# A vision tower on one core: the next image's cast ahead of the attention's roots, and the denominators ahead of the norm's affine

## The chip, the cores and the metric

The kernel runs on one core of one Trainium2 chip. The metric is the device time of one execution in microseconds (us); the time of a kernel is the median of its runs. The core has five engines with a queue each, worked off strictly in order: TensorE (PE in the profile, with its weight loads as PEld), VectorE (DVE), ScalarE (ACT), GpSimd (POOL) and SyncE (SP), which here only issues DMAs.

## The reference

The kernel computes a one-layer vision tower on 64 images of 3 x 224 x 224 in float32: patch embedding with a layer norm, an attention that is normalised per channel, and a feed-forward part of which each image uses the 768 of 3072 features that a router chose for it.

```python
p = x.reshape(64, 3, 14, 16, 14, 16).transpose(0, 2, 4, 1, 3, 5).reshape(64, 196, 768)
h = layernorm(p @ w_tok + b_tok) * gamma + beta            # 64 x 196 x 192

q, k, v = split(layernorm(h) @ w_qkv)
q, k = q / norm(q), k / norm(k)                            # per channel, norms over the 196 tokens
attn = q * k / (196 + sum(q) * sum(k))                     # elementwise; sums over the tokens
y = v * k * attn
h = h + y @ w_attn + b_attn

z = layernorm(h)
mask = top 768 of relu(mean(z) @ w1.T) @ w2.T              # per image
h = h + (relu((z @ w_mfc.T) * mask)) @ w_ffn.T
```

What the attention needs of an image, in the kernel's form: for each channel the sums of q and of k over the tokens, the sums of their squares, the square roots of these, a denominator made of both, and then one elementwise product of v, q, k squared and the denominator's reciprocal.

## The kernel before

The first stage handles one image per step; the middle part routes; the second stage runs the feed-forward. The change is in the first stage alone. Each engine runs `over_images`, a fully unrolled loop over 64 images and a lag, and its body `step1(n, p, i, on)` calls small functions for images of several ages: `on(4)` with `n - 4` means that in step n the engine works on image n - 4. So the order of the calls in an engine's `step1` is the order of its queue, and semaphores tie the queues together.

An image passes these places (lines of the functions' main operations):

- SP loads it (`load_x`, L405, six transfers) into one of two buffers of `arena`. The load of image n waits until POOL's subtraction of image n - 2 is done, and is issued behind `move_planes` (L411, three transfers) of that image.
- ACT casts it to float16 (`high_x`, L595, into `x_h`), POOL subtracts the cast from the image for the low part (`low_x`, L504), SP moves planes of both parts, and TensorE embeds it (`embed`, L1206 to L1210).
- DVE collects statistics (`collect`, L793, `aggregate`, L804), ACT takes the square roots of the variances for three norms of three images at once (`sqrt_of_var`, L577 and L578), DVE inverts them (`invert`, L813 and L815) and normalises (L824), POOL applies the affine (`affine`, L494 and L497), ACT makes the attention's norm (`normalise_h1`, L586).
- TensorE transposes that (L1218, L1220), ACT and DVE split the transposed tokens (`copy_hnT`, L609; `low_hnT`, L898), TensorE makes q, k and v (`qkv`, L1228 to L1234).
- ACT sums q and k and their squares (`attention_sums`, L629 to L641), POOL multiplies the sums and the squares (`sum_products`, L518 and L520), ACT takes roots (`attention_roots`, L649 and L651), POOL forms the denominators (`denominators`, L528 and L530), DVE inverts the last and forms the result (`attention_result`, L847, L852, L854), TensorE projects (`project`, L1265 and L1266), DVE adds the residual (`add_attention`, L865) and keeps pooled sums (`keep_pooled`, L877 and L878), POOL copies the new residual (`copy_fresh`, L512).
- Every other step carries a piece of the feed-forward's table: SP loads and stores it, TensorE transposes it (L1286, L1287), ACT and DVE round it (`high_tab`, L616 to L618; `low_tab`, L917).

ACT's queue in step n: cast of n, copy of the transposed tokens, attention sums of n - 6, (table), square roots of the variances, norm, attention's roots of n - 6. POOL's: subtraction of n, affine of n - 3, copy of the residual of n - 8, products and denominators of n - 6. `attention_roots` waits for POOL's products, `denominators` for ACT's roots.

Of the kernel before, what the change touches and what calls it, by code (L numbers as in the profile page):

```python
# [39 lines left out]
def vit_tower(nc, x, w_tok, b_tok, gamma, beta, w_qkv, w_attn, b_attn, w1, w2, w_mfc, w_ffn, out):  # L40
# [38 lines left out]
    with ctx:  # L79
# [253 lines left out]
        LAG1 = 8  # L333
        LAG2 = 4

        def over_images(eng, unroll, lag, body, after=None):

            for n in range(B + lag):
                body(n, n % unroll, n // unroll, lambda k, n=n: 0 <= n - k < B)
                if after and n in after:
                    after[n]()

        def at_least(eng, s, value):

            if not isinstance(value, int) or value > 0:  # L350
                eng.wait_ge(s, value)

        def by_pairs(p):

            return patches[p][0:KX, :, 0:JH].rearrange("p t (a k) -> p a t k", k=2)
# [106 lines left out]
        def _(pool):  # L462
# [27 lines left out]
            def affine(m):  # L490
                pool.wait_ge(z1_ready, m + 1)

                at_least(pool, h1_ready, m)
                pool.tensor_tensor(z2[0:HALF, :, :], z1[0:HALF, :, :], gam[0:HALF, :, :],  # L494
                                   ALU.mult).then_inc(z2_ready, 1)
                pool.wait_ge(z2_ready, m + 1)
                pool.tensor_tensor(image(m), z2[0:HALF, :, :], bet[0:HALF, :, :],  # L497
                                   ALU.add).then_inc(h1_ready, 1)

            def low_x(n, p):  # L500
                pool.wait_ge(x_h_ready, n + 1)

                at_least(pool, embed_done, n - 1)
                pool.tensor_tensor(x_l[0:KX, p, :, :, :], by_pairs(p), x_h[0:KX, p, :, :, :],  # L504
                                   ALU.subtract).then_inc(x_l_ready, 1)

            def copy_fresh(m, p):
                pool.wait_ge(resid_ready, m + 1)


                pool.sem_inc(pool_passed)
                pool.tensor_copy(image(m), fresh[0:HALF, p, :, :]).then_inc(fresh_copied, 1)  # L512

            def sum_products(m):
                pool.wait_ge(sums_ready, m + 1)

                at_least(pool, denom_ready, m)
                pool.tensor_tensor(sqsk[:, :], sums[:, 0, :], sums[:, 1, :], ALU.mult).then_inc(sqsk_ready, 1)  # L518
                pool.wait_ge(squares_ready, m + 1)
                pool.tensor_tensor(roots_in[:, :], squares[:, 0, :], squares[:, 1, :],  # L520
                                   ALU.mult).then_inc(roots_in_ready, 1)

            def denominators(m):
                pool.wait_ge(roots_ready, m + 1)
                pool.wait_ge(sqsk_ready, m + 1)

                at_least(pool, coef_ready, m)
                pool.tensor_tensor(denom[:, 0, :], roots[:, 0, :], sqsk[:, :], ALU.add).then_inc(denom0_ready, 1)  # L528
                pool.wait_ge(denom0_ready, m + 1)
                pool.tensor_tensor(denom[:, 1, :], denom[:, 0, :], roots[:, 1, :],  # L530
                                   ALU.mult).then_inc(denom_ready, 1)

            def step1(n, p, i, on):
                if on(0):
                    low_x(n, p)
                if on(3):
                    affine(n - 3)
                if on(8):
                    copy_fresh(n - 8, p)
                if on(6):  # L540
                    sum_products(n - 6)
                    denominators(n - 6)

            over_images(pool, 2, 8, step1, after={1: affine_weights})


# [24 lines left out]
        def _(act):  # L571
            def sqrt_of_var(c):

                act.wait_ge(ln_mv, c)

                at_least(act, ln_rs, c - 1)
                nc.scalar.activation(sd[0:HALF, 0, :], mv[0:HALF, 0, :, 1], ACT.Sqrt, bias=eps[0:HALF, 0:1])  # L577
                nc.scalar.activation(sd[0:HALF, 1:3, :], mv[0:HALF, 1:3, :, 1], ACT.Sqrt,  # L578
                                     bias=eps[0:HALF, 1:2]).then_inc(ln_sd, 1)
# [10 lines left out]
            def high_x(n, p):  # L590

                act.wait_ge(x_in[p], 32 * C_IN * (n // 2 + 1) if isinstance(n, int) else (n - p) * (16 * C_IN) + 32 * C_IN)

                at_least(act, embed_done, n - 1)
                nc.scalar.activation(x_h[0:KX, p, :, :, :], by_pairs(p), ACT.Copy).then_inc(x_h_ready, 1)  # L595
# [8 lines left out]
            def copy_hnT(m):  # L604
                act.wait_ge(hnT_done, m + 1)

                at_least(act, qkv_done, m)

                nc.scalar.activation(hnT_h[:, :, :].rearrange("p k t -> p (k t)"), ps[:, TRN, 0:2 * N], ACT.Copy,  # L609
                                     scale=S_HN).then_inc(hnT_h_ready, 1)  # L610

            def high_tab(c):
                act.wait_ge(tabT_done, c + 1)

                at_least(act, tab_out, 16 * c)
                nc.scalar.activation(tab_rows[:, 0:P], wm_in[:, 0:P], ACT.Copy, scale=S_MFC)  # L616
                nc.scalar.activation(tab_rows[:, 2 * P:2 * P + EB], wm_in[:, P:E], ACT.Copy, scale=S_MFC)
                nc.scalar.activation(tab_rows[:, 2 * E:3 * E], ps[0:CHUNK, TAB, 0:E], ACT.Copy,  # L618
                                     scale=S_FFN).then_inc(tab_h_ready, 1)

            def attention_sums(m, p):
                act.wait_ge(qkv_done, m + 1)

                at_least(act, vq_ready, m)
                at_least(act, sqsk_ready, m)
                at_least(act, roots_in_ready, m)
                at_least(act, roots_ready, m)
                at_least(act, y_ready, m - 1)
                nc.scalar.activation(q_s[:, 0, :], ps[:, QK_A, 0:N], ACT.Identity, accum_out=sums[:, 0, 0:1])  # L629
                nc.scalar.activation(q_s[0:EB, 1, :], ps[0:EB, QK_B, 0:N], ACT.Identity,  # L630
                                     accum_out=sums[0:EB, 0, 1:2])
                nc.scalar.activation(act_junk[:, 0, :], ps[:, QK_A, N:2 * N], ACT.Identity,
                                     accum_out=sums[:, 1, 0:1])

                nc.scalar.activation(act_junk[0:EB, 3, :], ps[EB:2 * EB, QK_B, 0:N], ACT.Identity,
                                     accum_out=sums[0:EB, 1, 1:2]).then_inc(sums_ready, 1)
                nc.scalar.activation(act_junk[:, 1, :], ps[:, QK_A, 0:N], ACT.Square, accum_out=squares[:, 0, 0:1])
                nc.scalar.activation(act_junk[0:EB, 2, :], ps[0:EB, QK_B, 0:N], ACT.Square,
                                     accum_out=squares[0:EB, 0, 1:2])
                nc.scalar.activation(k2[:, p, 0, :], ps[:, QK_A, N:2 * N], ACT.Square, accum_out=squares[:, 1, 0:1])  # L640
                nc.scalar.activation(k2[0:EB, p, 1, :], ps[EB:2 * EB, QK_B, 0:N], ACT.Square,  # L641
                                     accum_out=squares[0:EB, 1, 1:2]).then_inc(squares_ready, 1)

            def attention_roots(m):
                act.wait_ge(roots_in_ready, m + 1)
                act.wait_ge(squares_ready, m + 1)

                at_least(act, denom_ready, m)
                nc.scalar.activation(roots[:, 0, :], roots_in[:, :], ACT.Sqrt, scale=float(N * N))  # L649

                nc.scalar.activation(roots[:, 1, :], squares[:, 1, :], ACT.Sqrt,  # L651
                                     scale=(S_HN * S_QKV) ** 2).then_inc(roots_ready, 1)
# [24 lines left out]


            def step1(n, p, i, on):
                if on(0):  # L680
                    high_x(n, p)
                if on(5):
                    copy_hnT(n - 5)
                if on(6):
                    attention_sums(n - 6, p)
                if p == 1 and on(3):
                    high_tab(i - 1)
                if on(2) or on(8):
                    sqrt_of_var(n - 1)
                if on(4):  # L690
                    normalise_h1(n - 4, n - 1)
                if on(6):
                    attention_roots(n - 6)

            over_images(act, 2, LAG1 + 1, step1, after={1: high_wq, 2: copy_w2T})


            act.wait_ge(router_done, 1)
# [776 lines left out]
```

## Time and profile before

| | |
|---|---|
| median of 3 runs | 1283.19 us (1281.23 to 1283.23) |
| the profiled execution's own time | 1280.94 us |
| span of its trace | 1279.1 us, mean granted clock 0.932 |
| first stage | about 0 to 640 us; steady from about 100 to 560 us |
| middle part | about 640 to 740 us |
| second stage | about 740 us to the end |
| busy over the span | PE 85%, DVE 75%, POOL 63%, ACT 61% |

The profile is one execution; its times count from the span's start. An engine's busy share is an average over three stages with different limits, so what the change does is to be read from the first stage. A row of a timeline gives the start, the duration, the engine, the line and the operation with what it writes and reads; brackets at its end give the idle time before it and what ended it. Consecutive small operations of an engine overlap a little, so the distance of two starts is often shorter than the first one's duration.

### The profile page before, as it was taken

What the parts mean: (1) busy time and instruction counts of PE and PEld (TensorE: products, weight loads), DVE (VectorE), ACT (ScalarE), POOL (GpSimd) and SP (SyncE); (2) the same over time, 40 slices, a digit from 0 to 9 for tenths busy, and PEclk for the clock granted to TensorE, in tenths of its full rate; (3) what the DMA queues carried; (4) which work ended last, traced back from release to release, by engine and by line L of the source; (5) the groups of instructions that cost most, each with busy time, mean ns of one, the idle gap of its engine ahead of it and who ended that gap; (6) DMA issues with size and microseconds to landing.
All of it is one profiled execution on the core that took longest, in us unless ns stands there. A gap on an engine that the chain in (4) does not pass through costs nothing.

```text
span 1279.1 us, 35708 instructions
## 1 busy us (share of the span) xinstructions
PE 1080.9 (85%) x12640; PEld 1008.6 (79%) x12640; DVE 958.3 (75%) x3118; ACT 781.5 (61%) x2300; POOL 806.4 (63%) x953
## 2 busy tenths in 40 slices
PE   0689999999999999997731139999999999999998
PEld 0588888888888888886611139999999999899998
DVE  2457887777787778777468977877878778787784
ACT  2367777777777777775337415555555555555554
POOL 3457777777777777773100047777777777777773
PEclk9889999999999999998655559999999999999999
DMA  6786777777777677740000025555555555555553
GB/s 132 174 189 161 176 186 171 172 185 175 172 174 187 169 175 185 175 129 7 1 1 1 0 65 165 167 168 171 166 169 167 169 167 170 172 163 169 168 168 112
DMA packets 167749, 185.25 MB, mean 145 GB/s; under 512 B 30795, under 2 KB 149046, under 8 KB 167574
## 3 DMA queue, kind: packets, MB, share of 16 engines
q1 hardware_dynamic: 142998, 107.47, 34.9%
q0 software_dynamic: 24576, 75.52, 20.3%
q8 instruction: 101, 1.65, 0.6%
q14 instruction: 74, 0.61, 0.2%
HBM read 158.93 MB, written 14.35 MB: 135 GB/s over the span
## 4 chain that ended last, share of the span: by engine, by line
issue 26%; POOL 25%; PE 14%; DVE 13%; ACT 10%; DMA 6%; SPq 3%; DVEq 0%; ACTq 0%; POOLq 0%
POOL arena L560 24%; DMA arena<-ffn_table,index 5%; DVE stats L793 3%; PE ps L1265 2%; PE ps L1228 2%; PE ps L1266 2%; SPq L405 1%; ACT hn L586 1%; PE ps L1231 1%; DVE fresh L865 1%; DVE tab_rows L917 1%; PE ps L1229 1%; PE ps L1230 1%; PE ps L1233 1%; DVE mv L804 1%
## 5 line engine op out<-in xcount | busy, mean ns | idle before, releaser
L560 POOL DMA_INDIRECT arena<-ffn_table,index x384 | 395.8, 1031 | 228.2 <-issue 222.1
L504 POOL TENSOR_TENSOR work<-arena,work 128x1568 f16<-128x1568 f32 x64 | 203.6, 3181 | 98.1 <-ACT work L595 98.1
L749 ACT ACTIVATE work<-ps 128x392 f16<-128x392 f32 x192 | 95.5, 497 | 191.7 <-PE ps L1234 151.1
L1428 PE MATMUL ps<-arena,work 128*98 128x192 f16 x768 | 189.4, 247 | 10.7 <-DVE work L1149 9.1
L1208 PE MATMUL ps<-wtok_h,work 128*98 128x192 f16 x768 | 192.6, 251 | 0.0
L1210 PE MATMUL ps<-wtok_h,work 128*98 128x192 f16 x768 | 192.6, 251 | 0.0
L1209 PE MATMUL ps<-wtok_l,work 128*98 128x192 f16 x768 | 192.6, 251 | 0.0
L1430 PE MATMUL ps<-arena,work 128*98 128x192 f16 x768 | 188.9, 246 | 0.0
L1429 PE MATMUL ps<-arena,work 128*98 128x192 f16 x768 | 188.9, 246 | 0.0
L741 ACT ACTIVATE work<-ps 128x768 f16<-128x768 f16 x192 | 148.7, 809 | 28.1 <-PE ps L1401 25.8
L1127 DVE TENSOR_TENSOR index<-groups_f,ps 32x6 uint32<-32x6 f32 x256 | 38.8, 151 | 101.4 <-DMA arena<-ffn_table,index 98.5
L595 ACT ACTIVATE work<-arena 128x1568 f16<-128x1568 f32 x64 | 98.0, 1531 | 24.3 <-DMA arena<-in_x_dram 17.3
L586 ACT ACTIVATE hn<-resid,ln 98x192 f32<-98x192 f32 x128 | 63.1, 539 | 81.1 <-DVE ln L815 81.1
L1428 PEld LDWEIGHTS ps<-arena,work 128*98 128x98 f16 x768 | 95.1, 124 | 16.8 <-issue 15.7
L1149 DVE SCALAR_TENSOR_TENSOR work<-ps,work 128x392 f16<-128x392 f32 x192 | 98.5, 561 | 9.2 <-ACT work L749 6.8
L1208 PEld LDWEIGHTS ps<-wtok_h,work 128*98 128x98 f16 x768 | 98.6, 128 | 0.0
L1209 PEld LDWEIGHTS ps<-wtok_l,work 128*98 128x98 f16 x768 | 98.3, 128 | 0.0
L1210 PEld LDWEIGHTS ps<-wtok_h,work 128*98 128x98 f16 x768 | 98.3, 128 | 0.0
L1265 PE MATMUL ps<-wp_a,yT_a 128*98 128x192 f32 x256 | 68.3, 350 | 34.8 <-DVE pooled_b L878 34.8
L1231 PE MATMUL ps<-hnT_h,work 128*128 128x196 f16 x384 | 95.9, 250 | 0.0
L1228 PE MATMUL ps<-hnT_h,work 128*128 128x196 f16 x384 | 95.5, 249 | 0.0
L1230 PE MATMUL ps<-hnT_h,work 128*128 128x196 f16 x384 | 95.3, 248 | 0.0
(229 smaller groups left out, 3607.4 us busy)
## 6 DMA issues: line engine op xcount, KB each, us to landing
arena<-in_x_dram SPq DMA_DIRECT2D x384, 196.0 KB, 3.9
work<-work SPq DMA_DIRECT2D x192, 49.0 KB, 2.0
out_dram<-fresh SPq DMA_DIRECT2D x64, 147.0 KB
arena<-ffn_table,index POOLq DMA_INDIRECT x384
ffn_table<-tab_rows SPq DMA_DIRECT2D x32, 144.0 KB, 4.2
wm_in<-in_L_ffn_w_mfc_dram SPq DMA_DIRECT2D x32, 72.0 KB, 3.4
wf_a<-in_L_ffn_w_proj_dram SPq DMA_DIRECT2D x32, 48.0 KB, 3.2
wf_b<-in_L_ffn_w_proj_dram SPq DMA_DIRECT2D x32, 24.0 KB, 3.1
```

The source lines that it names most:

```text
L504: pool.tensor_tensor(x_l[0:KX, p, :, :, :], by_pairs(p), x_h[0:KX, p, :, :, :], ALU.subtract).then_inc(x_l_ready, 1)
L560: pool.indirect_dma_start(gathered[g][:, s, :], None, table, bass.IndirectOffsetOnAxis(index[g % 2][:, s:s + 1], 0)).then_inc(rows_in[g], 16)
L741: nc.scalar.activation(wT[:, s, :, :, :].rearrange("p a k f -> p (a k f)"), ps[:, WT[s % 2], :].bitcast(F16)[:, 0:6 * P], ACT.Copy).then_i ...
L1208: nc.tensor.matmul(o, x_h[:, p, j // 2, half, j % 2], wtok_h[:, j, :], start=False, stop=False)
L1209: nc.tensor.matmul(o, x_h[:, p, j // 2, half, j % 2], wtok_l[:, j, :], start=False, stop=False)
L1210: last = nc.tensor.matmul(o, x_l[:, p, j // 2, half, j % 2], wtok_h[:, j, :], start=False, stop=(j == JM - 1))
L1228: nc.tensor.matmul(o, w_high, hnT_h[:, 0, :], start=True, stop=False)
L1230: nc.tensor.matmul(o, w_low, hnT_h[:, 0, :], start=False, stop=False)
L1231: nc.tensor.matmul(o, w_last, hnT_h[:, 1, :], start=False, stop=False)
L1428: nc.tensor.matmul(o, hid_h[:, s, half], w_high, start=(s == 0), stop=False)
L1429: nc.tensor.matmul(o, hid_h[:, s, half], w_low, start=False, stop=False)
L1430: last = nc.tensor.matmul(o, hid_l[:, s, half], w_high, start=False, stop=(s == SLOTS - 1))
```

## The change

Two queues get another order; no instruction is added or left out. On ACT the cast of image n + 1 is issued in step n, behind the square roots of the variances, and the attention's roots follow it and stand ahead of the norm. The cast of image 0 is issued ahead of the loop, and the two one-off pieces of work between the first steps (`high_wq`, `copy_w2T`) are hung on the step before. On POOL products and denominators stand directly behind the subtraction, ahead of the affine and the copy of the residual.

```diff
             def step1(n, p, i, on):            # POOL
                 if on(0):
                     low_x(n, p)
+                if on(6):
+                    sum_products(n - 6)
+                    denominators(n - 6)
                 if on(3):
                     affine(n - 3)
                 if on(8):
                     copy_fresh(n - 8, p)
-                if on(6):
-                    sum_products(n - 6)
-                    denominators(n - 6)
...
             def step1(n, p, i, on):            # ACT
-                if on(0):
-                    high_x(n, p)
                 if on(5):
                     copy_hnT(n - 5)
                 if on(6):
...
                     high_tab(i - 1)
                 if on(2) or on(8):
                     sqrt_of_var(n - 1)
+                if on(-1):
+                    high_x(n + 1, 1 - p)
+                if on(6):
+                    attention_roots(n - 6)
                 if on(4):
                     normalise_h1(n - 4, n - 1)
-                if on(6):
-                    attention_roots(n - 6)
-
-            over_images(act, 2, LAG1 + 1, step1, after={1: high_wq, 2: copy_w2T})
+
+            high_x(0, 0)
+            over_images(act, 2, LAG1 + 1, step1, after={0: high_wq, 1: copy_w2T})
```

## Rows read from the trace of the kernel before

**Rows 1.** Busy time per engine from 100 to 500 us, then PEclk, DMA.

```profile
core 0: us, PE busy (x) PEld busy (x) DVE busy (x) ACT busy (x) POOL busy (x), PEclk, DMA share, GB/s
100.00:500.00 400.00, 382.96 (x3890) 353.71 (x3890) 317.55 (x1323) 307.44 (x1181) 292.83 (x374) 1.00 0.73 176
```

**Rows 2.** Waits, 100 to 500 us: total us, times, longest us.

```profile
POOL denom L528 <- ACT roots L651: 54.3, 47, 1.8
...
DVE coef L847 <- POOL denom L530: 43.9, 47, 0.9
...
PE ps L1265 <- DVE pooled_b L878: 17.0, 24, 1.5
```

**Rows 3.** The chain of waits, 299 to 335 us: start, us, what.

```profile
299.88 0.18 DVE coef L847
...
317.08 0.18 DVE coef L847
```

**Rows 4.** ACT's timeline, 308 to 327 us.

```profile
309.96 0.50 ACT L609 ACTIVATE hnT_h<-ps 128x392 f16<-128x392 f32 x1 [1.27 <-PE ps L1220]
...
314.09 0.29 ACT L578 ACTIVATE sd<-mv,eps 98x4 f32<-98x4 f32 x1
...
316.31 0.19 ACT L651 ACTIVATE roots<-squares 128x2 f32<-128x2 f32 x1
316.41 1.53 ACT L595 ACTIVATE work<-arena 128x1568 f16<-128x1568 f32 x1
317.91 0.50 ACT L609 ACTIVATE hnT_h<-ps 128x392 f16<-128x392 f32 x1
```

**Rows 5.** ACT's cast, 100 to 500 us: busy, mean ns, idle before.

```profile
L595 ACT ACTIVATE work<-arena 128x1568 f16<-128x1568 f32 x47 | 71.9, 1531 | 0.0
```

**Rows 6.** POOL's timeline, 308 to 327 us.

```profile
316.85 0.19 POOL L530 TENSOR_TENSOR denom<-denom,roots 128x2 f32<-128x2 f32 x1
318.02 3.18 POOL L504 TENSOR_TENSOR work<-arena,work 128x1568 f16<-128x1568 f32 x1 [0.98 <-ACT work L595]
321.17 0.99 POOL L494 TENSOR_TENSOR z<-z,gam 98x384 f32<-98x384 f32 x1
...
323.18 0.50 POOL L512 COPY resid<-fresh 98x384 f32<-98x384 f32 x1
323.64 0.20 POOL L518 TENSOR_TENSOR sqsk<-sums 128x2 f32<-128x2 f32 x1
```

**Rows 7.** DVE's timeline at the attention's result, steady part and drain.

```profile
317.28 0.42 DVE L852 SCALAR_TENSOR_TENSOR yT_a<-vq,coef,k 128x196 f32<-128x196 f32 x1
...
317.95 0.54 DVE L865 TENSOR_TENSOR fresh<-ps,resid 98x384 f32<-98x384 f32 x1
...
593.51 0.17 DVE L847 RECIPROCAL coef<-denom 128x2 f32<-128x2 f32 x1 [0.93 <-POOL denom L530]
593.71 0.93 DVE L852 SCALAR_TENSOR_TENSOR yT_a<-vq,coef,k 128x196 f32<-128x196 f32 x1
594.57 1.17 DVE L854 SCALAR_TENSOR_TENSOR yT_b<-vq,coef,k 64x196 f32<-64x196 f32 x1
595.66 0.54 DVE L865 TENSOR_TENSOR fresh<-ps,resid 98x384 f32<-98x384 f32 x1
```

**Rows 8.** POOL's timeline in the drain, 591 to 602 us.

```profile
593.43 0.99 POOL L494 TENSOR_TENSOR z<-z,gam 98x384 f32<-98x384 f32 x1
594.50 1.01 POOL L497 TENSOR_TENSOR resid<-z,bet 98x384 f32<-98x384 f32 x1
```

**Rows 9.** SP's timeline, 280 to 350 us: issue of planes and loads.

```profile
321.44 1.95 SPq L411 DMA_DIRECT2D work<-work  x3
323.43 3.86 SPq L405 DMA_DIRECT2D arena<-in_x_dram  x6
...
331.18 5.00 SPq L405 DMA_DIRECT2D arena<-in_x_dram  x6
```

**Rows 10.** Landing of L405's last two transfers from 326.0 us.

```profile
DMA to landing us min/median/max: 4.3/4.3/4.4
```

**Rows 11.** The page's DMA issues: KB each, median us to landing.

```profile
arena<-in_x_dram SPq DMA_DIRECT2D x384, 196.0 KB, 3.9
```

## The prediction

> **What bounds the kernel now.** I first set the stretches beside each other. The change touches only the first stage, the 64 images of embedding, norm, attention and pooling, so I read that stage in its steady part, from 100 to 500 us. TensorE is busy 383 of 400 us there at a granted clock of 1.00, which is its upper level, 2.4 GHz [rows 1]. So a change of order that only removes waits has little to win: even a stage with no TensorE gap would be 4% of this stretch shorter.
>
> Next come the waits. The longest belong to POOL and DVE and form one story: POOL stands 54.3 us before the denominators, waiting for ACT's roots, DVE then stands 43.9 us before L847, waiting for POOL's denominators, and TensorE stands 17.0 us before the projection, waiting for DVE's pooled sums [rows 2]. That is the loop of the kernel. The chain of waits confirms it and gives its length: L847 starts at 299.88 and, two steps later, at 317.08, so a pair of steps takes 17.20 us, 8.60 us an image [rows 3]. Between these two starts the chain goes from DVE's step to TensorE's projection, through qkv and the transposes to ACT's copy at 309.96, through the attention sums and the table copies to the square roots of the variances (the last begins at 314.09), then through DVE's inversion to ACT's norm, roots, POOL's denominators and L847 again [rows 3, 4].
>
> The third thing to see is what is not waited for. ACT's cast of the image never waits in this stretch: 47 casts with 0.0 us of idle time before them [rows 5]. The image loads are hidden, and I must ask how narrowly, since the change asks for them earlier.
>
> **The change, part by part.** No instruction is added or removed. Two orders change. ACT: the cast of image n+1 goes from the head of step n+1 to step n, behind the square roots of the variances, and the attention's roots follow it, ahead of the norm. POOL: products and denominators go from the end of the step to directly behind the subtraction. Before the stage settles nothing changes: the cast of image 0 is pulled out of the loop, that of image 1 falls into step 0, and the two one-off copies move one step with it, so ACT's order there is the same.
>
> *What the earlier roots give.* In the pair shown the last square root starts at 314.09 and lasts 0.29 us; such small operations overlap the next by 0.1 (the root at 316.31 ends 0.09 behind the next start), so ACT can go on at 314.28. L847 starts at 317.08, 2.80 us later. In the new order the same point is followed by the cast, 1.50 us from start to next start (316.41 to 317.91), 0.10 for the first root, 0.54 from the second root (316.31) to the second denominator operation (316.85), and 0.23 to L847: 2.37 us [rows 3, 4, 6]. The loop loses 0.43 and would take 16.77 us a pair. In the closing steps, 64 to 69, there is no cast to wait behind and the roots come earlier by the whole norm: 2.80 less 0.87 us, 1.9 a pair, at most 6 us in three pairs. Whether the loop has its slack elsewhere there I can't read from these rows, so I count half, 3 us less (0 to 6).
>
> *What the new place of the denominators costs DVE.* Behind the second denominator operation POOL now goes straight into the norm's affine, two operations of about 1 us that read SBUF, just when DVE starts the attention's result (L852 and L854, both with two inputs in SBUF). In the steady part the two never met, because POOL stood waiting for the next cast: from L847 at 317.08 to L865 at 317.95 is 0.87 us. In the drain, where there is no cast ahead, POOL already runs in this order, and there they meet: the affine's operations run 593.43 and 594.50, L852 takes 0.93 and L854 1.17 us, and L847 to L865 takes 593.51 to 595.66, 2.15 us. The difference is 1.28 us a step; POOL's own operations keep their 0.99 and 1.01 us [rows 3, 7, 8]. This DVE stretch lies on the loop above, so the loop becomes 16.77 + 1.28 = 18.05 us a pair. It passes this place once per pair. Below, if only L852 is caught (0.51 us, its length beyond 0.42), it is 17.3; the end above stands among the rivals. I take 1.28, the one row of the very same order.
>
> The Trainium skill bears on this place ("SBUF — State Buffer", section "Who interferes with whom"): a VectorE instruction with two SBUF inputs contends with a GpSimd one that reads SBUF, and whoever starts first holds the shared port while the other fully blocks. The drain's rows agree, as L852 ends 0.22 us and L854 0.23 us behind an affine operation. Read strictly, the rule would also let L852 hold up the second affine operation and that one L854, as in the second rival below: by the rows the loop is 18.05 us a pair and the time 1305, by the strict rule 18.6 and 1319.
>
> *What the earlier cast asks of the loads.* This is a second loop, new with the change, and I follow it from the start of one cast to that of the next but one, which uses the same buffer. From the cast: 1.50 to the first root, 0.10 to the second, 0.54 to the second denominator operation (2.14); 0.15 to the affine (L847 starts 0.23 behind that operation, and the affine 0.08 before L847, 593.43 against 593.51): 2.29; affine 2.01 (321.17 to 323.18): 4.30; copy of the residual 0.46 (to 323.64): 4.76; subtraction of the next image 3.18: it ends at 7.94 [rows 3, 4, 6, 7, 8]. The subtraction's end releases, on the DMA queue of SP, the moving of the planes and behind it the load of the image after next. Before, POOL's small work stood ahead of the cast's wait and ran beside it; now the denominators hold affine, copy and subtraction behind a root that stands behind the cast. How long from a subtraction's end to the landed image? The one that starts at 318.02 ends at 321.20; the planes are issued at 321.44, the six transfers of the image from 323.43 in 3.86 us, so the last starts at about 326.7, and lands 4.3 us later: 331.0, or 9.8 us [rows 6, 9, 10]. Below: without the 0.24 us that SP was late, and with the median landing of 3.9 us, 9.2 [rows 9, 11]. Above: a load whose issue takes 5.00 us, as the one at 331.18, gives 11.0 [rows 9]. I take 10.0, a little over the plain load, for the longer ones among them. The loop is then 7.94 + 10.0 = 17.9 us a pair (17.1 to 18.9). In the kernel before, the cast at 316.41 had room; the new order wants the image at 314.28, and that room is gone.
>
> *What else moves.* DVE works 318 of the 400 us and POOL 293, 13.7 and 12.6 us of a pair's 17.2 [rows 1]; with twice 1.28 DVE has 16.3, which stays under 18. ACT's norm now comes behind cast and roots, and waits less for DVE's inversion. The planes reach TensorE's embedding as late relative to the subtraction as before. TensorE's own floor, 383/400 of 17.2 or 16.5 us a pair, is not reached.
>
> **Sum.** Two loops of 18.05 and 17.9 us share ACT and POOL, and a late load in one is not made good in the other, so I take 18.1 against 17.20: +0.9 us a pair. Attention runs in steps 6 to 63 beside the casts, 58 steps; leaving out the first two it is 28 pairs: +25 us, and with the closing steps +22. The profiled execution took 1280.94 us, so 1303; the median of the runs shown is 2.25 us above it, so I say 1305 us.
>
> **Rivals.**
> - *The loads decide alone, at their long end.* SP's queue carries planes, images and the table's transfers, and issues are sometimes held up [rows 9]. At 11.0 us the second loop is 18.9 a pair, +1.7 x 28 = +48, less 3, on the median: 1328. For it: long issues occur. Against: with a longer pair the queue has more room. 0.15.
> - *The collision on DVE costs more than in the drain*, as the operations of POOL and DVE hold each other up in turn: POOL's first ends at 594.42, L852 then takes its whole 0.42 (594.84), POOL's second its 1.01 (595.85), L854 about 0.3 to L865: 2.65 us from L847 instead of 0.87, 1.8 more. That makes 18.6 a pair, +39 less 3: 1319. Against it: in the drain L865 comes at 595.66 [rows 7, 8]. 0.10. The rule quoted above from the Trainium skill, read strictly, is this rival.
> - *The other side: DVE is late enough to miss the affine.* If DVE comes to L847 more than 2 us after the denominators, no collision is left, and if loads land within 8.8 us of the subtraction the first loop alone rules, 16.77 a pair, 0.43 x 28 = 12 us less, and 3 more: 1268. The loads decide it from 9.2 us on, where the second loop is back near the old 17.2. For it: DVE's step gets later by collisions of its own. Against it: 8.8 us is under the lower bound worked out above. 0.06.
> - *Nothing to measure.* Both loops at their lower ends, 17.1 and 17.3, give no more than 3 us, which the closing steps may take back: 1280 to 1286. 0.07, of which 0.05 within 0.2%.
> - The forecast, both loops near 18: 1293 to 1318. 0.62.
>
> **How the numbers follow.** Faster by over 0.2% (some 2.6 us, about what a measurement of this kernel can tell from no change) 0.06; same 0.05; slower 0.62 + 0.15 + 0.10 + 0.02 = 0.89. The range leaves out the faster side and the lower ends, and the longest loads: 1288 to 1327.
>
> **What would show it.** The subtraction's starts lie 9.05 us apart instead of 8.6. ACT's cast gets idle time before it, put down to the image's DMA, about 0.5 us a step. POOL's wait for the cast disappears and its wait for the roots grows from 1.2 to over 2 us. L852 and L854 grow from 0.42 to about 0.9 and 1.2 us. The projection's wait for DVE grows. If L852 and L854 stay at 0.42, the first loop is wrong; if the cast never waits for a DMA, the second is. If the casts' start doesn't move ahead of the norm's, the change doesn't do what it says.

## The result and the profile after

The change makes the kernel a fifth slower: 1540.14 us (median of 4 runs, 1533.36 to 1548.72) against 1283.13 us, a ratio of 1.201 (1.195 to 1.207). The forecast was 1305 us, 1288 to 1327: the sign was right, the size was not: 257 us more where the forecast added 22.

The first stage takes all of it. Busy time per engine from 200 to 550 us, changed kernel; the granted clock stands behind POOL:

```profile
core 0: us, PE busy (x) PEld busy (x) DVE busy (x) ACT busy (x) POOL busy (x), PEclk, DMA share, GB/s
200.00:550.00 350.00, 267.01 (x2199) 240.95 (x2198) 260.25 (x749) 177.63 (x670) 163.14 (x211) 0.86 0.48 115
```

TensorE, 96% busy at a clock of 1.00 before [rows 1], is 76% busy at 0.86; DVE's share fell only from 79 to 74%. The subtractions' starts (55 images) show the step:

```profile
L504 POOL TENSOR_TENSOR work<-arena,work x55: 3148/3164/3197, 104.3 to 818.5; 128x1568 f16<-128x1568 f32 x55
```

(818.5 - 104.3) / 54 is 13.2 us a step, against 8.6 before [rows 3]. The waits, 200 to 600 us (total us, times, longest us):

```profile
POOL denom L528 <- ACT roots L651: 193.8, 30, 7.6
ACT sd L577 <- DVE mv L805: 97.6, 29, 4.5
...
DVE z L825 <- POOL z L494: 88.1, 30, 4.0
PE ps L1278 <- DVE fresh L866: 83.7, 29, 3.3
...
ACT work L595 <- PE ps L1211: 32.8, 25, 1.9
```

POOL waits 6.5 us a step for the roots where it waited 1.2 [rows 2]. Two waits are new: DVE's normalisation of the embedded image (L825) waits for POOL's affine, and ACT's cast waits for TensorE's embedding. No cast waits for a DMA, so the load loop of the prediction is not what sets this time. And one DVE operation has grown out of all proportion, the copy of four numbers a partition that keeps the norm's factors (`keep_ln`, L873; L872 in the kernel before, where it took 0.16 us):

```profile
L873 DVE COPY ffn_ln<-ln 98x4 f32<-98x4 f32 x26 | 98.6, 3794 | 0.0
...
L853 DVE SCALAR_TENSOR_TENSOR yT_a<-vq,coef,k 128x196 f32<-128x196 f32 x26 | 11.0, 423 | 0.9
L855 DVE SCALAR_TENSOR_TENSOR yT_b<-vq,coef,k 64x196 f32<-64x196 f32 x26 | 10.6, 408 | 0.0
```

The attention's result, where I had forecast the collision, keeps its 0.42 and 0.41 us. One step on POOL:

```profile
406.36 0.20 POOL L530 TENSOR_TENSOR denom<-denom,roots 128x2 f32<-128x2 f32 x1
406.51 1.00 POOL L494 TENSOR_TENSOR z<-z,gam 98x384 f32<-98x384 f32 x1
407.58 1.01 POOL L497 TENSOR_TENSOR resid<-z,bet 98x384 f32<-98x384 f32 x1
408.53 0.51 POOL L512 COPY resid<-fresh 98x384 f32<-98x384 f32 x1
408.99 3.16 POOL L504 TENSOR_TENSOR work<-arena,work 128x1568 f16<-128x1568 f32 x1
```

The same stretch on DVE:

```profile
407.61 0.86 DVE L825 TENSOR_SCALAR z<-ps,mv,ln 98x192 f32<-98x192 f32 x2 [2.99 <-POOL z L494]
408.39 3.79 DVE L873 COPY ffn_ln<-ln 98x4 f32<-98x4 f32 x1
412.10 0.15 DVE L848 RECIPROCAL coef<-denom 128x2 f32<-128x2 f32 x1
```

Read the two together. DVE's small copy begins at 408.39, while POOL is in the affine's second operation, and ends at 412.18, just behind the subtraction that ends at 412.15. POOL went from affine to copy to subtraction without a pause. In the kernel before it stood still behind the denominators until the next cast came [rows 6]; now the cast is long done.

From here the step closes on itself: L848 at 412.10, the residual, then two branches, of which the longer goes through TensorE. Its pooling products wait 3.29 us for DVE's residual, and the embedding behind them runs slowly:

```profile
412.00:414.00 2.00, 0.35 (x4) 0.39 (x4) 1.82 (x7) 0.00 (x0) 0.46 (x3) 1.00 0.08 25
414.00:416.00 2.00, 2.00 (x15) 1.97 (x16) 1.82 (x13) 0.00 (x0) 0.00 (x0) 0.55 0.34 104
416.00:418.00 2.00, 2.00 (x15) 2.00 (x14) 1.61 (x8) 0.48 (x2) 0.00 (x0) 0.60 0.97 256
```

TensorE was busy 0.35 of 2 us, and the granted clock then fell to 0.55 to 0.60, near its lower level, 1.2 GHz. From its first product to its last start the embedding takes 2.91 us here (414.65 to 417.56); the one before it, at a clock of 1.00, took 1.50 (408.62 to 410.12). The embedding's end releases the cast at 418.21, the cast the roots, the roots the denominators, the affine, L825 at 421.53, the blocked copy, and L848 again at 426.02: 13.92 us.

### The profile page after: what moved, and what is told of

Its sections match the earlier page's. It is cut to its first block and busy times, and to the rows that moved or that the text cites. A ratio compares the mean times of both kernels' runs of the same rounds, so it can differ in the third digit from the quotient of the medians.

```text
span 1531.6 us, 35708 instructions
## 1 busy us (share of the span) xinstructions
PE 1185.1 (77%) x12640; PEld 1091.5 (71%) x12640; DVE 1128.0 (74%) x3118; ACT 787.2 (51%) x2300; POOL 803.5 (52%) x953
## 5 line engine op out<-in xcount | busy, mean ns | idle before, releaser
L1210 PE MATMUL ps<-wtok_l,work 128*98 128x192 f16 x768 | 220.4, 287 | 0.0
L1209 PE MATMUL ps<-wtok_h,work 128*98 128x192 f16 x768 | 220.4, 287 | 0.0
L1211 PE MATMUL ps<-wtok_h,work 128*98 128x192 f16 x768 | 219.8, 286 | 0.0
L873 DVE COPY ffn_ln<-ln 98x4 f32<-98x4 f32 x64 | 210.4, 3288 | 0.2
L1278 PE MATMUL ps<-ffn_ln,fresh 98*128 98x1 f32 (+1 forms) x512 | 64.9, 239 | 146.5 <-DVE fresh L866 145.7
L825 DVE TENSOR_SCALAR z<-ps,mv,ln 98x192 f32<-98x192 f32 x128 | 55.1, 472 | 163.6 <-POOL z L494 163.6
L1278 PEld LDWEIGHTS ps<-ffn_ln,fresh 98*128 98x128 f32 (+1 forms) x512 | 60.6, 185 | 158.0 <-issue 156.1
L1211 PEld LDWEIGHTS ps<-wtok_h,work 128*98 128x98 f16 x768 | 117.0, 152 | 0.0
L1210 PEld LDWEIGHTS ps<-wtok_l,work 128*98 128x98 f16 x768 | 116.7, 152 | 0.0
L1209 PEld LDWEIGHTS ps<-wtok_h,work 128*98 128x98 f16 x768 | 116.1, 151 | 0.0
L577 ACT ACTIVATE sd<-mv,eps 98x2 f32<-98x2 f32 x70 | 20.6, 294 | 180.6 <-DVE mv L805 180.5
L609 ACT ACTIVATE hnT_h<-ps 128x392 f16<-128x392 f32 x64 | 31.8, 497 | 157.0 <-PE ps L1221 157.0
```

The costliest lines, as they stand in the source:

```text
L873: nc.vector.tensor_copy(ffn_ln[0:HALF, bass.ds(m, 1), :, :].rearrange("p b h k -> p (b h) k"), ln[0:HALF, 2, :, :]).then_inc(ffn_ln_kept, 1)
L1209: nc.tensor.matmul(o, x_h[:, p, j // 2, half, j % 2], wtok_h[:, j, :], start=False, stop=False)
L1210: nc.tensor.matmul(o, x_h[:, p, j // 2, half, j % 2], wtok_l[:, j, :], start=False, stop=False)
L1211: last = nc.tensor.matmul(o, x_l[:, p, j // 2, half, j % 2], wtok_h[:, j, :], start=False, stop=(j == JM - 1))
L1278: last = nc.tensor.matmul(o, fresh[0:HALF, p, h, chans], ffn_ln[0:HALF, bass.ds(m, 1), h, 0], start=(h == 0), stop=(h == 1))
```

## The experiments

Three theories stood against each other. **A**: there is one buffer `z1` between DVE's normalisation and POOL's affine, so DVE waits in each step for the affine of the image before; the change put that affine behind the roots and closed a loop of one step. **B**: DVE operations with two inputs in SBUF, and DVE's copies within SBUF, are kept out as long as POOL works without a pause, and the change lets POOL work without one just when DVE is released. **C**: the cast ahead of the roots, with its wait for the embedding. Each ratio is against the kernel before on the same chip.

**POOL's order alone.** Edit: the changed kernel's POOL part, the ACT part as before.

```diff
                 if on(0):
                     low_x(n, p)
+                if on(6):
+                    sum_products(n - 6)
+                    denominators(n - 6)
...
-                if on(6):
-                    sum_products(n - 6)
-                    denominators(n - 6)
```

> POOL's new order alone, ACT's as before. Theory A (one buffer z1: DVE's normalisation of the next embedded image waits until POOL's affine has read the last one, the affine now stands behind the roots, and DVE's copy L872 behind that wait runs into POOL's unbroken affine, copy and subtraction): the loop stays, with the norm in it instead of the cast: about 13 us a step, 1490 to 1540 us, L872 near 3.7 us. Theory C (the cast ahead of the roots, which waits for the embedding, is the cause): about 1283 us, since the cast is back in its place.

Measured: 1542.34 us, 1.200 (1.197 to 1.203), the whole loss of the change, with L872 at 3.79 us on average and 2.8 us of wait for the affine. So the loss does not need C: without the cast ahead of the roots nothing is better. That the norm takes its place there is how I read it.

**ACT's order alone.** Edit: the changed kernel's ACT part, the POOL part as before.

```diff
+                if on(-1):
+                    high_x(n + 1, 1 - p)
+                if on(6):
+                    attention_roots(n - 6)
                 if on(4):
                     normalise_h1(n - 4, n - 1)
...
```

> ACT's new order alone, POOL's as before, so the affine does not wait for roots. Theory A: no wait of DVE for the affine behind the roots; but the subtraction now follows the denominators at once and holds up L853 by some 3 us: about 10 us a step, 1340 to 1420 us. Theory C (cast ahead of the roots): nearly all of the loss stays, above 1480 us.

Measured: 1418.40 us, 1.101 (1.097 to 1.106), the upper end. POOL's timeline and DVE's in one step:

```profile
401.77 3.18 POOL L504 TENSOR_TENSOR work<-arena,work 128x1568 f16<-128x1568 f32 x1
404.91 1.12 POOL L494 TENSOR_TENSOR z<-z,gam 98x384 f32<-98x384 f32 x1
...
402.05 3.12 DVE L853 SCALAR_TENSOR_TENSOR yT_a<-vq,coef,k 128x196 f32<-128x196 f32 x1
405.09 1.15 DVE L855 SCALAR_TENSOR_TENSOR yT_b<-vq,coef,k 64x196 f32<-64x196 f32 x1
```

No wait for `z1` here, and still DVE is caught: the pause behind the denominators is gone because the cast is ready, the subtraction starts 0.28 us ahead of L853, and L853 takes 3.12 us. So each half of the change alone takes POOL's pause away or fills it.

**Two buffers for z1.** Edit, on the changed kernel (the second buffer lies in `hi_vals`, which only the second stage uses):

```diff
-                at_least(dve, z2_ready, m)
+                at_least(dve, z2_ready, m - 1)
...
+        z1s = [z1[:, :, :], hi_vals[:, :, :, :].rearrange("p g a h -> p (g a h)").bitcast(F32)[:, 0:2 * E]
+               .rearrange("p (h e) -> p h e", h=2)]
```

> The changed kernel with two buffers for z1 (the second in space that only the second stage uses), so DVE's normalisation waits for the affine of one image earlier. Theory A: the wait before L825 (2.9 us a step) and the 3.79 us of L873 both vanish, and what is left are the two loops of the prediction, 17.9 to 18.1 us a pair: 1290 to 1330 us. Theory B (collisions of DVE with an unbroken POOL are the cause, whatever DVE waits for): some DVE operation is caught by the subtraction all the same, above 1450 us.

Measured: 1472.32 us, 1.146 (1.143 to 1.148). A falls as the main cause: the wait of L825 is gone and 68 us come back (1540 to 1472), but the loss is handed on to the attention's result (L857 is L855 of the changed kernel):

```profile
405.33 0.17 DVE L850 RECIPROCAL coef<-denom 128x2 f32<-128x2 f32 x1
405.53 0.94 DVE L855 SCALAR_TENSOR_TENSOR yT_a<-vq,coef,k 128x196 f32<-128x196 f32 x1
406.39 4.74 DVE L857 SCALAR_TENSOR_TENSOR yT_b<-vq,coef,k 64x196 f32<-64x196 f32 x1
411.06 0.54 DVE L868 TENSOR_TENSOR fresh<-ps,resid 98x384 f32<-98x384 f32 x1
```

From L850 to L868 it is 5.73 us. The first operation has the drain's length, 0.93 us [rows 7]; the second does not stop behind the affine as it did there, but goes on through copy and subtraction.

**The small copy ahead of the wait.** Edit, on the changed kernel, DVE:

```diff
+                if on(7):
+                    keep_ln(n - 7, n)
                 if on(1):
                     normalise_embedded(n - 1, 1 - p, n)
-                if on(7):
-                    keep_ln(n - 7, n)
```

> The changed kernel with DVE's copy of the norm's factors ahead of the normalisation that waits for the affine, so it runs while POOL stands still: it takes 0.16 us again. Theory A: the next operation behind the wait that needs the second port, L853, is caught by the subtraction instead (3 us and more), and the time stays at 1500 to 1550 us. If that copy alone is the cause: 3.6 us a step less, near 1340 us.

Measured: 1490.28 us, 1.160 (1.157 to 1.164), a little under the range given. The block is handed to the next operation in line, with the same length to 0.01 us:

```profile
L853 DVE SCALAR_TENSOR_TENSOR yT_a<-vq,coef,k 128x196 f32<-128x196 f32 x29 | 110.2, 3798 | 1.0
...
L873 DVE COPY ffn_ln<-ln 98x4 f32<-98x4 f32 x28 | 4.7, 170 | 1.0
```

So it is not that copy. In these runs it is whatever operation of the kinds in B comes first behind DVE's release.

**A pause for POOL.** Edit, on the changed kernel: one wait more.

```diff
+                if on(6):
+                    pool.wait_ge(y_ready, n - 5)
                 if on(8):
                     copy_fresh(n - 8, p)
```

> The changed kernel with one wait more: POOL waits for DVE's attention result before it copies the residual, so its run of affine, copy and subtraction has a gap in which DVE gets the port. Theory B (DVE's operations with two SBUF inputs, and its copy, are kept out until POOL's unbroken run ends): L873 falls from 3.79 to under 1 us and the added wait makes the kernel faster, about 10.4 us a step, 1340 to 1390 us; the wait of L825 for the affine stays. If the wait for the one buffer z1 were the larger part: no gain, 1500 us or more.

Measured: 1340.78 us, 1.042 (1.040 to 1.045). A wait added to an engine takes 199 us off. The copy falls to 0.22 us and the wait for `z1` stays at 2.8 us a step:

```profile
DVE z L827 <- POOL z L494: 104.0, 37, 5.2
...
ACT work L597 <- DMA arena<-in_x_dram: 23.5, 19, 2.7
```

```profile
L875 DVE COPY ffn_ln<-ln 98x4 f32<-98x4 f32 x37 | 8.3, 224 | 0.0
```

This is the experiment that decides between A and B: the wait for `z1` is still there, at nearly its full length, and four fifths of the loss are gone. TensorE's granted clock from 200 to 550 us is back at 0.99.

**Roots ahead of the cast.** Edit, on the changed kernel, ACT: the two are exchanged.

```diff
+                if on(6):
+                    attention_roots(n - 6)
                 if on(-1):
                     high_x(n + 1, 1 - p)
-                if on(6):
-                    attention_roots(n - 6)
```

> The changed kernel with the attention's roots ahead of the cast on ACT. Theory B: POOL's run behind the denominators stays unbroken, so the 3.79 us of L873 stay, and only the cast (1.45 us) and its wait for the embedding (1.1 us) leave the loop: about 10.9 us a step, 1400 to 1440 us. Theory C (the cast ahead of the roots is the cause): below 1320 us.

Measured: 1428.17 us, 1.110 (1.107 to 1.112). The time came as B has it, and 112 us come back, so the cast's place has a part in the changed kernel's loss. But not all of B's picture came: L873 fell to 1.82 us on average and L816, which also has two inputs in SBUF, rose from 0.17 to 1.56.

The averages hide two cases. From 200 to 550 us, 22 of the 31 copies begin at the same place, 0.80 to 0.81 us into the affine's second operation, and POOL goes on to the copy of the residual without a pause each time. In 14 of them ACT's cast for the subtraction behind had ended, by 0.41 us or more, when L873 began: all 14 take 3.78 to 3.82 us. In the other 8 the cast ended 0.18 us or more after L873's start: all 8 take 0.21 to 0.23 us. One of each:

```profile
282.45 1.55 ACT L595 ACTIVATE work<-arena 128x1568 f16<-128x1568 f32 x1 [1.36 <-PE ps L1211]
283.47 0.23 DVE L873 COPY ffn_ln<-ln 98x4 f32<-98x4 f32 x1
...
291.27 1.52 ACT L595 ACTIVATE work<-arena 128x1568 f16<-128x1568 f32 x1
294.03 3.80 DVE L873 COPY ffn_ln<-ln 98x4 f32<-98x4 f32 x1
```

So B as worded is too coarse. In these rows DVE is kept out not by every unbroken run, but where the subtraction could already follow. This is read from one trace; no edit tried it alone.

**Two buffers and the pause.** The two edits together.

> Two buffers for z1 and the added wait of POOL together. Theory B: L855 near 0.9 and L857 near 1.2 us as in the drain of the kernel before, and what is left are the two loops of the prediction at 18.1 to 18.3 us a pair: 1290 to 1335 us. If something else is behind it, above 1350 us.

Measured: 1322.09 us, 1.028 (1.025 to 1.030). DVE's two operations now have the drain's lengths, and the chain of waits is the load loop of the prediction:

```profile
L859 DVE SCALAR_TENSOR_TENSOR yT_b<-vq,coef,k 64x196 f32<-64x196 f32 x37 | 43.1, 1166 | 0.0
L857 DVE SCALAR_TENSOR_TENSOR yT_a<-vq,coef,k 128x196 f32<-128x196 f32 x38 | 35.3, 928 | 1.6 <-DVE coef L852 0.3
```

```profile
326.06 3.20 POOL work L506
...
333.86 0.61 SPq L407
334.51 5.23 DMA arena<-in_x_dram
...
341.20 0.19 ACT roots L653
...
343.12 1.17 DVE yT_b L859
...
344.93 3.20 POOL work L506
```

From one subtraction to the next but one, through SP, the image's landing, the cast, the roots and the attention's result: 18.87 us, where the prediction had 17.9. The image lands 10.5 us after the subtraction's end (334.51 + 5.23 less 329.26); I had 10.0.

**Two buffers and a short gap.** Edit, on the kernel with two buffers: POOL waits for its own affine instead of for DVE.

```diff
+                if on(3):
+                    pool.wait_ge(h1_ready, n - 2)
                 if on(8):
                     copy_fresh(n - 8, p)
```

> Two buffers for z1, and POOL waits for the end of its own affine before it copies the residual (a gap of about 0.1 us, no wait for DVE). Theory B, in the form that a caught DVE operation gets the port in the first gap of POOL's run, however short: L857 falls from 4.7 to about 1.2 us and the time to 1300 to 1330 us, as with the wait for DVE. If the gap must be as long as the DVE work, L857 stays above 4 us and the time near 1470 us.

Measured: 1312.75 us, 1.022 (1.019 to 1.024). POOL and DVE:

```profile
407.57 1.01 POOL L499 TENSOR_TENSOR resid<-z,bet 98x384 f32<-98x384 f32 x1
408.77 0.50 POOL L514 COPY resid<-fresh 98x384 f32<-98x384 f32 x1 [0.19 <-POOL resid L499]
...
407.63 1.17 DVE L859 SCALAR_TENSOR_TENSOR yT_b<-vq,coef,k 64x196 f32<-64x196 f32 x1
```

A gap of 0.19 us on POOL takes 3.6 us from a DVE operation.

**The short gap with one buffer.** The same edit on the changed kernel.

> The changed kernel with its one z1 buffer and the same short gap ahead of the copy of the residual. Theory B: L873 gets in at the gap (under 1 us instead of 3.79), but the gap is over before L853 and L855 come, and one of them is caught by copy and subtraction instead, 3 us and more: 1470 to 1550 us, little or no gain. If a gap by itself were the cure: near 1341 us, as with the wait for DVE.

Measured: 1504.13 us, 1.172 (1.169 to 1.176). As expected, the gap comes once and three operations need it:

```profile
L857 DVE SCALAR_TENSOR_TENSOR yT_b<-vq,coef,k 64x196 f32<-64x196 f32 x28 | 105.9, 3784 | 0.0
...
L855 DVE SCALAR_TENSOR_TENSOR yT_a<-vq,coef,k 128x196 f32<-128x196 f32 x28 | 11.9, 423 | 1.0
L875 DVE COPY ffn_ln<-ln 98x4 f32<-98x4 f32 x28 | 6.3, 224 | 0.0
```

The copy and L855 pass in the gap, L857 comes behind it and is kept out for 3.78 us.

**Only the roots ahead of the norm.** Edit, on the kernel before, ACT:

```diff
+                if on(6):
+                    attention_roots(n - 6)
                 if on(4):
                     normalise_h1(n - 4, n - 1)
-                if on(6):
-                    attention_roots(n - 6)
```

> The kernel before with nothing but the attention's roots ahead of the norm on ACT. POOL's products still stand behind affine and copy, so the roots wait for them and hold up the norm and the cast: roots, norm 0.89, cast 1.5, subtraction 3.2, affine 2.05, copy 0.46, products and root 0.5 make a loop of about 8.7 us a step: 1283 to 1295 us, no gain. If the order of roots and norm alone made the gain of the products-early kernel: near 1273 us.

Measured: 1293.65 us, 1.009 (1.006 to 1.012): slightly slower, as the loop of 8.7 us a step has it.

**Products early, denominators at the end.** Edit, on the kernel before (`affine_end` is the affine's second operation, cut off); on ACT the roots ahead of the norm as above, the cast in its old place.

```diff
                 if on(3):
                     affine(n - 3)
+                if on(6):
+                    sum_products(n - 6)
+                if on(3):
+                    affine_end(n - 3)
                 if on(8):
                     copy_fresh(n - 8, p)
                 if on(6):
-                    sum_products(n - 6)
                     denominators(n - 6)
```

> The kernel before, with POOL's products between the two operations of the affine, the denominators left at the end of POOL's step, and the attention's roots ahead of the norm on ACT; the cast stays in its place. Theory B: POOL still pauses for the cast behind the denominators, so L852 and L854 keep 0.42 us, and the denominators come 0.9 us earlier: L847 follows DVE's previous step without a wait, 16.5 to 16.8 us a pair, 1263 to 1275 us. If earlier denominators are bad by themselves: 1285 us or more.

Measured: 1272.82 us, 0.989 (0.988 to 0.991), faster than both kernels. 200 to 550 us, and POOL behind the denominators:

```profile
200.00:550.00 350.00, 345.67 (x3493) 317.76 (x3491) 291.85 (x1182) 273.25 (x1056) 259.61 (x336) 1.00 0.76 181
```

```profile
413.28 0.20 POOL L532 TENSOR_TENSOR denom<-denom,roots 128x2 f32<-128x2 f32 x1
416.24 3.19 POOL L506 TENSOR_TENSOR work<-arena,work 128x1568 f16<-128x1568 f32 x1 [2.77 <-ACT work L600]
```

POOL pauses 2.8 us for the cast, the attention's result keeps 0.42 and 0.41 us, and TensorE is busy 98.8% of the stretch, so little is left to win there by order. The roots ahead of the norm gained nothing by themselves; whether the early products alone would give it was not tried.

## Why the prediction was wrong

The step that failed is the first loop's term for the collision: its cost, how often it passes, and which operation it catches. The prediction had the mechanism, DVE and POOL meeting behind the denominators, and sized it by the drain: "I take 1.28, the one row of the very same order." It was not the very same order. In the kernel before, the drain's POOL had this row behind the two that I read [rows 8]:

```profile
596.37 0.50 POOL L512 COPY resid<-fresh 98x384 f32<-98x384 f32 x1 [0.85 <-DVE fresh L865]
```

POOL paused there, because the copy waited for DVE's residual, and no subtraction followed. In the changed kernel's steady part it does not pause, and the blocked operation waits until the subtraction ends: 3.79 us in each step, and for L873, not for L852 and L854. DVE comes to that copy during the affine because of the wait for `z1`, which the prediction had at nothing. With that wait out of the way the term falls on the attention's result after all and measures 5.73 less 0.87, or 4.86 us a step, instead of 1.28; and it does not pass once a pair, as I had it, since with this size the loop closes in one step. When POOL is made to pause in the kernel with two buffers, L852 to L870 takes 2.14 us, the term is 1.27, and the kernel takes 1.02 to 1.03 times the one before.

- *The signs that the prediction named*: POOL's wait for the cast is gone from 200 to 600 us and its wait for the roots grew, as said. But the attention's two operations stay at 0.42 and 0.41 us, by which the first loop is wrong, and no cast waits for a DMA, by which the second is; the projection's wait for DVE shrank, from 17.0 to 7.8 us in 400.
- *"The longest"* waits: the longest from 100 to 500 us is none of POOL's or DVE's but ACT's norm waiting for L815 (61.1 us against POOL's 54.3), a DVE operation that POOL blocks in every other step; the last section returns to it.

```profile
ACT hn L586 <- DVE ln L815: 61.1, 47, 2.1
```

- *The first loop's gain*, 0.43 us a pair from earlier roots, can't be seen in the changed kernel; that earlier denominators are worth something is shown by the kernel with the products early, where POOL keeps its pause.
- *The second loop, the loads*: not in force in the changed kernel, whose casts wait for no DMA from 200 to 600 us. With pause and two buffers it is the chain in the pair shown, 18.9 us against 17.9 (17.1 to 18.9).
- *A wait I did not list*: L825's wait for the affine over the one buffer `z1`. "What else moves" goes through DVE's work, not through what DVE waits for. It has its part: 68 us alone, 19 us (1341 to 1322) once POOL pauses.
- *"Which stays under 18"*, of DVE's work a pair: false with the true term. In the kernel with two buffers and no pause DVE is busy 326 of the 350 us from 200 to 550, blocked time included.
- *The rivals*: the one on the collision pointed the right way and was still too small, as it let each block end with one POOL operation. The rule cited there from the Trainium skill ("SBUF — State Buffer", "Who interferes with whom"), by which the loser blocks for the whole instruction, agrees with the drain's rows and is too mild for the steady part: there the block lasted over three instructions, 3.79 and 4.74 us. That a copy is among the operations which can be caught agrees with the same section; L873 shows it.
- *TensorE's clock* was not in the sum. It fell from 1.00 to 0.86 over the stage, behind TensorE's waits, and is back at 0.99 where POOL pauses. In the step shown it makes the embedding 1.41 us longer (2.91 less 1.50) ahead of the cast that waits for it, where a step grew by 4.6 (13.2 less 8.6). How much of the 257 us it carries was not taken apart.

Of the loss of 257 us, then, POOL's pause gives back 199 alone, the roots ahead of the cast 112 alone, the second buffer 68 alone, pause and buffer together 218; these can't be added. What remains with pause or gap and two buffers, 2.2 to 2.8%, is of the size that the prediction had reckoned as the whole, 1.7%.

## What to carry to other kernels

A wait on one engine can be what lets another engine work: before work is moved into an idle stretch of GpSimd, look which VectorE operations with two SBUF inputs, and which copies, run in that stretch now. A price read where the pattern occurs elsewhere holds only if the engine also stops there as it will here; look at the row behind the last one you count. And where a step is moved behind a wait, list who waits for its outputs and for its inputs to be free: a single buffer is such a wait.

## What the hardware showed unasked

- A copy of 98 x 4 numbers took 3.79 us, 30 times out of 30 within 3.78 to 3.81, beginning during one POOL operation while two more followed without a gap. In the kernel with two buffers a gap of 0.19 us was enough to let the waiting operation in.
- Not every border between two POOL operations keeps DVE out. Behind the subtraction and ahead of the affine (ACT's order alone) L853 got in, and the affine's first operation grew from 0.99 to 1.12 us. And the kernel before already had a blocked operation, which the prediction passed over: from 200 to 500 us, 18 of 35 times, L815 (two inputs in SBUF, otherwise 0.17 us) was caught by the affine's second operation and let in at its end, although the copy of the residual followed at once [rows 6]:

```profile
322.51 0.75 DVE L815 SCALAR_TENSOR_TENSOR ln<-mv,ln 98x6 f32<-98x6 f32 x1
```

There no subtraction stood behind that copy. With the two cases of L873 (roots ahead of the cast) this points at the subtraction that could follow at once; what tells the borders apart in general was not tried and stays open.
